# Products of the rope and of the MLP gate written to SBUF instead of PSUM

### Which function is being tuned?

```python
q, k = (q * cos + rotate_half(q) * sin, k * cos + rotate_half(k) * sin)
...
v_out = jax.nn.silu(mi @ v_gate) * (mi @ v_up) @ v_down
l_out = jax.nn.silu(mi @ l_gate) * (mi @ l_up) @ l_down
hidden_states = hidden_states + jnp.where(vm, v_out, l_out)
```

### Which lines change?

In the rope, the cosine product goes to a buffer of its own in SBUF and is issued first; before, it overwrote the product in PSUM, after the sine products, which had to be read first. The sum reads two SBUF buffers. In the MLP, h is written to an SBUF buffer `act_h`; before, it overwrote the up product in PSUM. ScalarE and VectorE read it there for the high and the low part. TensorE's waits ahead of products and transposes that reuse those banks are now on the writing of h (`f_glu_made`), and no longer on the end of its low part (`f_h_lo`). In the last MLP tile GpSimd waits, ahead of every third low part of a weight chunk, for the low part of h of an earlier step.

```diff
--- before.py
+++ after.py
@@ -885,7 +885,7 @@
             "b_turned", "b_hi", "b_lo", "b_roped", "b_v", "b_ones", "b_scattered", "b_v_scattered"))
         b_x = [fv(4096 + TB * ROW * i, (TB, ROW)) for i in range(3)]
         b_xn, b_qk, b_vs = fv(11056, (TB, DIM)), fv(13104, (TB, 2 * DIM)), fv(17200, (TB, VROW))
-        b_sin = [fv(19824 + 1024 * i, (HEADS, HD)) for i in range(2)]
+        b_cos, b_sin = [[fv(19312 + 1024 * i + 512 * n, (HEADS, HD)) for i in range(2)] for n in range(2)]
         b_parts = [both(8192 + 4096 * i, (KT, TILE)) for i in range(2)]
 
         whole_by = [min(BATCHES, -(-(TILE * (n + 2) - 1) // SEQ)) for n in range(TILES)]
@@ -1068,18 +1068,17 @@
                 for j in range(tb(n)):
                     now = ps[:, b_bank(n, which) + j, :].rearrange("p (h d) -> p h d", h=HEADS)
                     table = b_x[(2 - n) % 3][:, j, :]
-                    by_sin = b_sin[j % 2]
+                    by_cos, by_sin = b_cos[j % 2], b_sin[j % 2]
+                    dve.tensor_tensor(by_cos, now, table[:, COS:COS + HD].unsqueeze(1).to_broadcast([P, HEADS, HD]),
+                                      ALU.mult).then_inc(*d_steps.up())
                     half = HD // 2
                     for a in range(2):
                         dve.tensor_tensor(by_sin[:, :, a * half:(a + 1) * half], now[:, :, (1 - a) * half:(2 - a) * half],
                                           table[:, SIN + a * half:SIN + (a + 1) * half].unsqueeze(1).to_broadcast(
                                               [P, HEADS, half]), ALU.mult).then_inc(*d_steps.up())
                     dve.wait_ge(*d_steps.now())
-                    dve.tensor_tensor(now, now, table[:, COS:COS + HD].unsqueeze(1).to_broadcast([P, HEADS, HD]),
-                                      ALU.mult).then_inc(*d_steps.up())
-                    dve.wait_ge(*d_steps.now())
                     dve.tensor_tensor(b_roped_rows(n)[:, j, which * DIM:(which + 1) * DIM].rearrange("p (h d) -> p h d", h=HEADS),
-                                      now, by_sin, ALU.add).then_inc(b_roped, 1)
+                                      by_cos, by_sin, ALU.add).then_inc(b_roped, 1)
 
             b_means(dve, 1)
             dve.wait_ge(b_turned, KT)
@@ -2057,7 +2056,7 @@
         f_down_done, f_y_made = sem("f_down_done"), sem("f_y_made")
         f_x = [fv(4096 + TB * ROW * i, (TB, ROW)) for i in range(3)]
         f_cd, f_xn, f_y = fv(11056, (TB, DIM)), fv(13104, (TB, DIM)), fv(18224, (TB, DIM))
-        act_t, act_a = fv(15152, (2, TILE)), fv(16176, (2, TILE))
+        act_t, act_a, act_h = fv(15152, (2, TILE)), fv(16176, (2, TILE)), fv(17200, (2, TILE))
         fx_hi, fx_lo = both(8192, (KT, TILE))
         h_hi, h_lo = both(12288, (2, TILE))
 
@@ -2116,6 +2115,9 @@
 
             def lows(end):
                 for m in range(made[0], min(end, M_END)):
+                    step, part = divmod(m - M_F - F_CHUNKS * (TILES - 1) - 9, 3)
+                    if step >= 0 and part == 0:
+                        pool.wait_ge(f_h_lo, FT * (TILES - 1) + step + 1)
                     ring_low(pool, m)
                 made[0] = max(made[0], end)
 
@@ -2170,7 +2172,7 @@
                     act.wait_ge(f_glu_made, n + 1)
                     if n >= 2:
                         act.wait_ge(product, f_used(f_down((n - 2) // FT, (n - 2) % FT)))
-                    act.copy(h_hi[:, n % 2, w], ps[:, f_pair(tile, 2 + i) + 1, w]).then_inc(f_h_hi, 1)
+                    act.copy(h_hi[:, n % 2, w], act_h[:, n % 2, w]).then_inc(f_h_hi, 1)
                     if i == 6 and tile + 1 < TILES:
                         f_squares(act, tile + 1)
                 if tile + 1 < TILES:
@@ -2180,7 +2182,7 @@
             if half == 0:
                 pe.wait_ge(*f_normed.at(blocks(tile + 1)))
             if tile:
-                pe.wait_ge(f_h_lo, FT * tile - 1 + half)
+                pe.wait_ge(f_glu_made, FT * tile - 1 + half)
             for t in (2 * half, 2 * half + 1):
                 for j in range(tb(tile)):
                     last = pe.transpose(ps[:, f_pair(tile, half) + t % 2, j * P:(j + 1) * P],
@@ -2193,7 +2195,7 @@
                 if i < 2:
                     pe.wait_ge(*f_lo_made.at(KT * tile + 2 * i + 2))
                 else:
-                    pe.wait_ge(f_h_lo, FT * tile + i - 1)
+                    pe.wait_ge(f_glu_made, FT * tile + i - 1)
                 for up in range(2):
                     whi, wlo = ring_chunk(pe, f_glu(tile, i) + up)
                     for k in range(KT):
@@ -2275,10 +2277,10 @@
                                              ALU.add, ALU.mult).then_inc(f_acted, 1)
                     dve.wait_ge(f_acted, n + 1)
                     dve.wait_ge(product, f_used(f_glu(tile, i) + 1))
-                    dve.scalar_tensor_tensor(ps[:, bank + 1, w], act_a[:, s, w], 0.5, ps[:, bank + 1, w],
+                    dve.scalar_tensor_tensor(act_h[:, s, w], act_a[:, s, w], 0.5, ps[:, bank + 1, w],
                                              ALU.mult, ALU.mult).then_inc(f_glu_made, 1)
                     dve.wait_ge(f_h_hi, n + 1)
-                    low(dve, h_lo[:, s, w], ps[:, bank + 1, w], h_hi[:, s, w]).then_inc(f_h_lo, 1)
+                    low(dve, h_lo[:, s, w], act_h[:, s, w], h_hi[:, s, w]).then_inc(f_h_lo, 1)
                     if i == 5 and tile + 1 < TILES:
                         f_add(dve, tile + 1)
                     if i == 7 and tile + 1 < TILES:
```

### What did one profiled run look like?

One profiled execution on the slowest core, in us unless ns is written; L12 is line 12 of the kernel. 1 busy time (PEld: TensorE's weight loads), 2 busy tenths in 40 slices (PEclk: granted clock), 3 DMA queues, 4 the chain that ended last, 5 costly groups with the idle time before them and its releaser, 6 DMA issues.

```text
span 2214.0 us, 40563 instructions
## 1 busy us (share of the span) xinstructions
PE 2110.9 (95%) x16042; PEld 1819.0 (82%) x16042; DVE 1266.6 (57%) x1910; ACT 1052.6 (48%) x1875; POOL 879.1 (40%) x741
## 2 busy tenths in 40 slices
PE   7999999999888889997999999988999999999998
PEld 6899998888777768886888888877888888888888
DVE  6755547765589994545666666653434344443433
ACT  5344335344278775443565555544334333343334
POOL 2211027676535334542111111104555554545547
PEclk9999999999999999998999999999999999999999
DMA  6433335665554446656777777645333343433434
GB/s 240 136 138 125 126 145 176 218 229 205 199 187 142 136 162 234 233 195 194 230 233 212 216 211 213 205 132 192 118 127 115 127 163 119 133 117 121 124 95 129
DMA packets 155613, 373.70 MB, mean 169 GB/s; under 512 B 40160, under 2 KB 60992, under 8 KB 145696
## 3 DMA queue, kind: packets, MB, share of 16 engines
q1 hardware_dynamic: 136416, 310.70, 44.1%
q0 software_dynamic: 18720, 60.29, 7.6%
q10 hardware_dynamic: 288, 0.11, 0.0%
HBM read 269.28 MB, written 100.93 MB: 167 GB/s over the span
## 4 chain that ended last, share of the span: by engine, by line
PE 83%; DVE 11%; DMA 3%; issue 1%; ACT 1%; SPq 1%; POOLq 0%; POOL 0%; DVEq 0%; ACTq 0%
PE ps L111 21%; PE ps L113 21%; PE ps L112 21%; PE ps L1848 5%; PE ps L1880 3%; PE ps L1867 3%; DVE f_arena L1311 2%; DVE c_max L1306 2%; PE ps L688 2%; DVE e_negmax L1970 2%; DMA f_arena<-qk_rows 2%; DVE c_sum L1317 1%; PE ps L1895 1%; PE ps L2186 1%; DVE f_arena L1328 1%
## 5 line engine op out<-in xcount | busy, mean ns | idle before, releaser
L111 PE MATMUL ps<-r_arena 128*128 128x512 f32 (+6 forms) x2410 | 893.4, 371 | 12.7 <-DVE r_arena L179 7.6
L113 PE MATMUL ps<-r_arena 128*128 128x512 f32 (+6 forms) x2410 | 882.1, 366 | 0.0
L112 PE MATMUL ps<-r_arena 128*128 128x512 f32 (+6 forms) x2410 | 882.0, 366 | 0.0
L179 POOL TENSOR_TENSOR r_arena<-f_arena,r_arena 128x512 fp32r<-128x512 f32 (+1 forms) x434 | 579.1, 1357 | 560.3 <-ACT r_arena L201 415.9
L111 PEld LDWEIGHTS ps<-r_arena 128*128 128x128 f32 (+2 forms) x2410 | 455.5, 189 | 76.6 <-POOL r_arena L179 6.1
L113 PEld LDWEIGHTS ps<-r_arena 128*128 128x128 f32 (+2 forms) x2410 | 454.5, 189 | 65.8
L112 PEld LDWEIGHTS ps<-r_arena 128*128 128x128 f32 (+2 forms) x2410 | 455.7, 189 | 60.2
L201 ACT CAST r_arena<-f_arena 128x512 fp32r<-128x512 f32 x400 | 236.5, 623 | 171.9 <-PE ps L113 130.0
L1970 DVE TENSOR_REDUCE e_negmax<-ps 112x3 f32<-112x1125 f32 (+1 forms) x192 | 230.1, 1198 | 133.1 <-PE ps L1848 132.9
L2274 DVE SCALAR_TENSOR_TENSOR f_arena<-f_arena,ps 128x512 f32<-128x512 f32 (+1 forms) x88 | 57.5, 653 | 235.4 <-ACT f_arena L2169 230.5
L1763 ACT ACTIVATE f_arena<-ps 125x896 f32<-125x896 f32 x192 | 165.2, 916 | 44.1 <-PE ps L1867 44.1
(11 more groups left out here) (213 smaller groups left out, 2569.2 us busy)
## 6 DMA issues: line engine op xcount, KB each, us to landing
f_arena<-weights SPq DMA_DIRECT2D x400, 256.0 KB, 3.0
r_arena<-k_rows SPq DMA_DIRECT2D x192, 188.0 KB, 3.6
k_rows<-r_arena SPq DMA_DIRECT2D x64, 376.0 KB, 3.1
f_arena<-rows SPq DMA_DIRECT2D x14, 1160.0 KB, 5.2
f_arena<-qk_rows SPq DMA_DIRECT2D x32, 448.0 KB, 3.9
f_arena<-mem_n SPq DMA_DIRECT2D x8, 1536.0 KB, 6.7
f_arena<-mem_e SPq DMA_DIRECT2D x32, 376.0 KB, 4.8
f_arena<-mem_t SPq DMA_DIRECT2D x16, 750.0 KB, 5.7
```

Of the source, the lines that this page charges most:

```text
L111: first = pe.matmul(out, w_hi, x_hi, start=start, stop=False)
L112: pe.matmul(out, w_hi, x_lo, start=False, stop=False)
L113: return first, pe.matmul(out, w_lo, x_hi, start=False, stop=stop)
L179: return engine.tensor_tensor(out, source, high.bitcast(F32), ALU.subtract)
```

### What were the times without the change?

| | |
|---|---|
| median of 3 runs | 2217.22 us (2215.93 to 2217.73) |
| profiled execution | 2215.93 us, span 2214.0 us |
| mean granted clock of TensorE | 0.983 |
| TensorE matmul busy | 2110.9 us (95%) |
| VectorE busy | 1266.6 us (57%) |
| ScalarE busy | 1052.6 us (48%) |
| GpSimd busy | 879.1 us (40%) |
| chain that ended last | TensorE 83%, VectorE 11%, DMA 3% |

### What was expected?

TensorE was taken to set the time in both places; about 0.1 us gained at the last rope and 0 to 0.1 us at the MLP end, summed as -0.1 us, rounded to no change: 2217.1 us, range 2214.3 to 2221.5.

### Did it help?

The edit cost 1.3% of the run time.

The changed kernel took 2245.25 us (median of 4 runs, 2243.88 to 2252.59) against 2217.47 us before (by then the median of 4 runs). Its ratio to the kernel before is 1.0129, with a 95% interval of 1.0107 to 1.0151: slower by 1.3%, about 28 us.

A forecast was written before the change was run, and what follows sets the result against it.

The forecast's parts named there:

- TensorE bounds both places, so only what makes it wait counts.: Query/key/value stage and last MLP tile: TensorE busy throughout; shorter VectorE work pays only at the last rope and MLP step.
- An SBUF-only instruction grows by at most 1.1 us beside GpSimd.: Rope sum and low part of h: each can grow by up to 1.1 us, from 677 ns best against 1775 ns median.
- VectorE has 18 us free per tile and the additions are at most 9 us, so TensorE will not notice.: Rope: eight sums add at most 9 us of VectorE work per tile of about 31 us, with 18 us free.
- The prediction's own rival: Rope: sums nearly all contended, normalising 1 to 2 us late in seven tiles, 10 us, giving 2227 us; slower had 0.10.
- In the last MLP tile GpSimd stays ahead even at 0.2 us more per step.: Last MLP tile: GpSimd's three low parts take 3.8 us per step against TensorE's 4.26 us, so GpSimd stays ahead.
- GpSimd's new wait asks for a step long done.: Last MLP tile: GpSimd's added wait asks for a step long done; no size of its own was given.
- The rope block gets 0.05 us shorter.: Last rope: perhaps 0.05 us less per block of about 2.13 us; two blocks on the chain, so about 0.1 us.

### Why was the prediction wrong?

The prediction said that the time would not change (-0.1 us); it rose by 28 us, 1.3%. The main cause is that VectorE instructions with two SBUF inputs, which the change brought into the rope and the MLP, were held behind unbroken runs of GpSimd subtractions, up to 11.6 us each, and TensorE then waited for them. With nothing but a sum of four SBUF elements per partition added to each rope block of the kernel before, the kernel took 2243.8 us against 2219.4 us, and the first of those sums, 0.16 us of work, was held for 10.8 us, to the end of a run of twelve GpSimd subtractions.

- *TensorE bounds both places, so only what makes it wait counts.* Right, and it is why the loss isn't larger: sixty rope sums took 99.2 us where 0.69 us each would be 41 us, and TensorE's waits for them came to 11.0 us. By the traces the rest of the query, key and value stage's 19.5 us is mostly the lower clock behind such waits and the end of the stage. In its first tile 4.0 us of waits went with a stretch of matmuls 0.43 us apart instead of 0.23, and from the second tile's transposes to the third's the two traces differ by 8.9 us (40.66 against 31.72 us); the end of the stage, from its last transposes on, took 3.1 us more.
- *An SBUF-only instruction grows by at most 1.1 us beside GpSimd.* This is the step that failed. The figure came from one line in the MLP stage, whose median was 1775 ns against 677 ns undisturbed, and it was read as a ceiling for every such instruction. It is a waiting time, and that line shows its mildest form. In the kernel before, GpSimd and VectorE (L2236, four sums) stood there as follows:

```profile
1566.51 4.69 POOL L179 TENSOR_TENSOR r_arena<-f_arena,r_arena 128x512 fp32r<-128x512 f32 x3 [4.37 <-ACT r_arena L201]
1566.55 5.80 DVE L2236 TENSOR_TENSOR f_arena<-f_arena 128x512 f32<-128x512 f32 x4
```

GpSimd's three follow each other without a pause, and yet no sum of that line took over 1.805 us: the first three of the four each waited for one subtraction and got in. In the rope most of the eight sums of a tile fared alike (0.7 to 1.7 us, beside single subtractions or pairs), but one in each of the seven full tiles did not get in between: it was held for 4.5 to 5.0 us by runs of five, for 7.05 us by a run of six, and for 11.6 us by the run of twelve, each time to the run's end. With that one run cut into shorter ones by waits on finished rope blocks, and no work taken away, the first sum fell to 1.6 us and the stage from 288.7 to 281.1 us (whole kernel 2237.2 us).

- *VectorE has 18 us free per tile and the additions are at most 9 us, so TensorE will not notice.* The sum over the tile was fair in its method, but what mattered was where in the tile the time fell. One hold in the first tile exceeded the whole allowance of 9 us. The value product of the same tile, which in this kernel waits for the roped queries, then stood still four times, 4.0 us in all; at the start of each of the third to sixth tiles the first product waited 0.7 us for the rope of the keys of the tile before. The prediction's own rival, 10 us because the normalising comes late for the transposes, had the right stage and sign but another path: TensorE waited for rope sums and never ahead of the transposes.
- *In the last MLP tile GpSimd stays ahead even at 0.2 us more per step.* GpSimd did: its subtractions were still 1.25 us each. The prediction had looked at the wrong one of the two. A run of 23 subtractions in one piece was before its eyes, and with the change the low part of h had to get in beside such a run; one was held for 7.0 us by a run of eight, TensorE stood for 3.9 us, and the tile took 62.8 us for 56.2 us. The MLP part alone took 2224.5 us against 2219.4 us, the rope part alone 2239.2 us.
- *GpSimd's new wait asks for a step long done.* Wrong, by the same mis-sized term. The wait was met 0.36 us late and was what ended GpSimd's run; without it the run was nine long and the hold 8.2 us, with no difference in time that could be measured (2246.0 us).
- *The rope block gets 0.05 us shorter.* With GpSimd quiet two blocks in a row start 1.98 us apart (367.24 and 369.22 us), against 2.13 us before: a gain of 0.15 us per block, true and without weight.

The trace of the kernel before did hold the size of the effect. In the first tile of the rope stage, VectorE's timeline:

```profile
361.78 3.99 DVE L1044 TENSOR_SCALAR t_ss<-t_ss 128x4 f32<-128x4 f32 x1
```

The median of that line is 0.17 us. This instance, with one SBUF input and an SBUF output, ended at 365.77 us, and GpSimd's twelve subtractions of that kernel ended at 365.73 us. The Trainium skill, page "SBUF — State Buffer", section "SBUF: two separate sides", describes the port pair that VectorE and GpSimd have in common as "an exclusive lock, not a bandwidth split": a VectorE instruction needs it when it has two SBUF inputs and GpSimd's instruction reads SBUF, or when it runs in what the page calls a 2-port performance mode, and whoever starts first keeps the pair for its whole instruction. The traces agree that the operands decide: the cosine product, which reads PSUM, took 682 ns in the mean of the same stretch. The held row above has a single SBUF input, so by that rule it would have to have run in such a mode, which no run here shows. Holding for one instruction fits the sums of up to 1.805 us in the MLP stage and not the holds to the end of a run; there the measurement, twelve subtractions and not one, decides.

Two things stay open. The first is what lets VectorE in after one subtraction in one place and makes it wait for the whole rest of the run in another. The traces show a pattern, which no run tested: every instruction that was held for more than 3 us came when GpSimd had gone straight into its current subtraction from another one or from a scatter, and those that came during the first subtraction after a pause got in after that one. Coming in the midst of a run is not enough to be held to its end, though: with the long run cut up, a sum that came during the fourth of six subtractions took 1.67 us and got in. The second is whether the holds of 4.5 to 5.0 us in the later tiles account for all of the 1 to 2 us that each of them lost. They were not cut up one by one.

### What carries over to other kernels?

Before an operand of a VectorE instruction is moved from PSUM to SBUF, look at what GpSimd does at that moment in its timeline, and count its longest run without a pause, not its busy share: an instruction with two SBUF inputs may wait for the whole run, however small it is, and a median taken where it got in after one subtraction does not bound that wait. Look for the longest instance of a line, not only its mean or median, and ask what the other engine did just then. Where such an instruction can't be avoided, a PSUM operand for it, or waits that open a pause in GpSimd's work right where it is needed, bring the time back; here four waits in one tile gave 8 of 28 us.

### What did the runs show that was not expected?

- A VectorE sum of 128x4 elements took 0.16 us with GpSimd idle and 10.84 us beside a run of twelve 128x512 subtractions; it ended 0.02 us after them.
- By the long holds GpSimd was hardly slowed: its run of twelve took 14.98 us in the changed kernel and 15.04 us before. Where VectorE got in after one subtraction, GpSimd paid: the second and third of the three subtractions at 1566.51 us took 1.74 us each, against a median of 1.29 us in the undisturbed run of 23.
- VectorE's instructions with a PSUM operand were not held by the same run: two sine products of 0.41 us each, at 354.9 us, just ahead of the 11.6 us sum.
- A 3.0 us idle time of TensorE was followed by some 10 us at a granted clock of about half, and its window from 365 to 375 us holds 13 matmuls, where the kernel before has 46.
